# DLRM tower with three CIN layers: first layer-2 products split into two chunks of one tile, and the h2 and y steps of odd pairs moved from layer 1 into layer 2

**Profiler page.** One profiled execution on the slowest core, in us unless ns is written; L12 is line 12 of the kernel. 1 busy time (PEld: TensorE's weight loads), 2 busy tenths in 40 slices (PEclk: granted clock), 3 DMA queues, 4 the chain that ended last, 5 costly groups with the idle time before them and its releaser, 6 DMA issues.

```text
span 360.9 us, 4142 instructions
## 1 busy us (share of the span) xinstructions
PE 305.0 (85%) x1638; PEld 138.0 (38%) x1638; DVE 287.0 (80%) x141; ACT 89.1 (25%) x167; POOL 235.4 (65%) x236
## 2 busy tenths in 40 slices
PE   0029859399997999899989998999899989999990
PEld 0019523033333435344333353434343544432370
DVE  1000599399999999999979999999699999968800
ACT  1001021511108003701180019001620171014020
POOL 4757757897675977897759778977493029306600
PEclk9999969969999999999999999999999999999996
DMA  6407995967990897199507996779259865000000
GB/s 233 108 5 239 411 389 160 395 256 250 403 385 4 317 428 295 20 373 417 233 2 272 165 352 251 257 273 413 100 194 243 308 284 229 4 2 0 0 2 0
DMA packets 21413, 78.25 MB, mean 217 GB/s; under 512 B 10545, under 2 KB 15409, under 8 KB 17170
## 3 DMA queue, kind: packets, MB, share of 16 engines
q1 hardware_dynamic: 10322, 75.35, 55.9%
q10 hardware_dynamic: 6976, 1.58, 2.2%
q0 software_dynamic: 4096, 1.06, 2.0%
HBM read 76.39 MB, written 1.57 MB: 216 GB/s over the span
## 4 chain that ended last, share of the span: by engine, by line
PE 59%; DVE 15%; DMA 11%; issue 6%; POOL 4%; ACT 2%; SPq 1%; ACTq 0%; DVEq 0%
PE acc L614 48%; DMA x0sh_own<-x_scratch 8%; DVE x0sh_shared L555 5%; DVE ring L531 4%; POOL gath L303 4%; DVE ring L545 3%; PE x_ps L614 3%; PE aux L735 2%; DMA x_scratch<-x_t 2%; PE aux L635 1%; DVE x0sh_shared L560 1%; ACT x_ps L373 1%; PE aux L716 1%; PE aux L722 1%; DMA gath<-table,rows_sb 1%
## 5 line engine op out<-in xcount | busy, mean ns | idle before, releaser
L614 PE MATMUL acc<-ring,w_sb 128*64 128x512 f32 x640 | 147.6, 612 | 11.4 <-DVE ring L531 7.4
L303 POOL DMA_INDIRECT gath<-table,rows_sb x128 | 121.3, 948 | 43.4 <-issue 34.6
L333 POOL TENSOR_TENSOR x0sh_own<-x0sh_own,x_sb 128x1024 f32<-128x1024 f32 x34 | 79.5, 2374 | 41.8 <-ACT x_sb L373 41.8
L545 DVE TENSOR_TENSOR ring<-x0sh_own,x_ps 128x2048 f32<-128x2048 f32 x48 | 106.2, 2290 | 0.0
L614 PEld LDWEIGHTS acc<-ring,w_sb 128*64 128x64 f32 x640 | 54.0, 141 | 93.7 <-issue 70.4
L614 PE MATMUL acc<-x0sh_own,w_sb 128*64 128x512 f32 x336 | 74.7, 594 | 0.0
L560 DVE TENSOR_TENSOR x0sh_own<-x0sh_own,x_ps 128x2048 f32<-128x2048 f32 (+1 forms) x30 | 65.6, 2251 | 0.0
L531 DVE TENSOR_TENSOR ring<-x0sh_own,aux 128x2048 f32<-128x2048 f32 x16 | 36.0, 2289 | 35.2 <-DMA x0sh_own<-x_scratch 29.7
L373 ACT ACTIVATE x_ps<-acc 64x512 f32<-64x512 f32 x62 | 35.3, 570 | 78.7 <-PE acc L614 67.2
L614 PEld LDWEIGHTS acc<-x0sh_own,w_sb 128*64 128x64 f32 x336 | 25.5, 137 | 43.7 <-issue 41.5
L545 DVE TENSOR_TENSOR ring<-x0sh_shared,x_ps 128x2048 f32<-128x2048 f32 x16 | 36.0, 2291 | 0.4 <-PE acc L614 0.4
(11 more groups left out here) (51 smaller groups left out, 117.2 us busy)
## 6 DMA issues: line engine op xcount, KB each, us to landing
x0sh_own<-x_scratch SPq DMA_DIRECT2D x23, 2048.0 KB, 15.7
x0sh_shared<-x_scratch SPq DMA_DIRECT2D x8, 2048.0 KB, 7.7
x0rep<-x_scratch SPq DMA_DIRECT2D x8, 512.0 KB, 7.6
gath<-table,rows_sb POOLq DMA_INDIRECT x128
x0sh_own<-x_scratch SPq DMA_DIRECT2D x2, 1024.0 KB, 7.9
w_sb<-w SPq DMA_DIRECT2D x2, 512.0 KB, 5.5
x_scratch<-x_t ACTq DMA_DIRECT2D x8, 128.0 KB, 2.0
x0far<-x_scratch SPq DMA_DIRECT2D x8, 128.0 KB, 8.2
```

The lines of the kernel that those rows point to most:

```text
L303: pool.indirect_dma_start(out=gath[p % 2][:, D * jj:D * jj + D], out_offset=None, in_=table, in_offset=bass.IndirectOffsetOnAxis(ap=rows_s ...
L333: nc.gpsimd.tensor_tensor(chunk, chunk, x2_sb[:], ALU.mult).then_inc(p2_pool, 1)
L545: nc.vector.tensor_tensor(ring[:, turn % RING, :, :], x0_chunks(q, GC * g, GC), x1_bc, ALU.mult).then_inc(ring_ready, 1)
L614: last = nc.tensor.matmul(to[64 * t:64 * t + 64, :], w, prod[:, TILE * t:TILE * t + TILE], start=start, stop=stop)
```

**Timings so far.**

- time, median of 3 runs: 362.23 us (362.2 to 365.03)
- profiled execution, its own time: 363.27 us
- its span: 360.9 us
- mean granted TensorE clock: 0.972
- PE, TensorE matmul, busy: 305.0 us (85%)
- DVE, VectorE, busy: 287.0 us (80%)
- ACT, ScalarE, busy: 89.1 us (25%)
- POOL, GpSimd, busy: 235.4 us (65%)
- chain that ended last, by engine: PE 59%, DVE 15%, DMA 11%, issue 6%

**Reference program.**

```python
def _L0_rec_ref(embeddings, W0, W1, W2):     # M = 32 fields, D = 16 columns, 64 channels a layer
    x0 = embeddings
    xk = x0
    outs = []
    for W in (W0, W1, W2):
        xk = jax.nn.relu(jnp.einsum('bmd,bhd,mhk->bkd', x0, xk, W))
        outs.append(jnp.sum(xk, axis=2))
    return jnp.concatenate(outs, axis=1)
e = jnp.stack([tbl_0[ids[:, 0]], ..., tbl_31[ids[:, 31]]], axis=1)      # 512 x 32 x 16
z = _L0_rec_ref(e, L0_rec_W0, L0_rec_W1, L0_rec_W2)
h = jnp.concatenate([z, dense_ctx], axis=1)                             # 512 x 208
h = jnp.maximum(h @ W_top1 + b_top1, 0.0)                               # 512
h = jnp.maximum(h @ W_top2 + b_top2, 0.0)                               # 256
y = h @ W_top3
```

**Change tried.** The products of the shared buffer (chunks 12 to 15) were made in two steps, one for each tile of 512 columns over all four chunks. Now the two steps by tile cover chunks 12 and 13 only, and chunks 14 and 15 become one more step of both tiles, ahead of the other VectorE chunks of layer 2. In odd pairs but the last, TensorE's h2 goes from ahead of layer 1's third group to ahead of layer 2's fourth group, and y from ahead of the fifth to ahead of the seventh group of layer 2; ScalarE finishes h2 behind the copy of the transposed x0. Waits are changed to fit.

```diff
--- before.py
+++ after.py
@@ -168,11 +168,11 @@
 
             if p == NP - 1:
                 return ((12, 1), (13, 1), (14, 2), (0, 2), (4, 2), (6, 2), (10, 1))
-            return ((0, 2), (4, 2), (6, 2), (10, 1 if p == NP - 2 else 2))
+            return ((14, 2), (0, 2), (4, 2), (6, 2), (10, 1 if p == NP - 2 else 2))
 
         def late_dve_chunks(p):
 
-            return dve_chunks(p)[2:] if p == NP - 2 else ()
+            return dve_chunks(p)[3:] if p == NP - 2 else ()
 
         def dve_steps(p):
 
@@ -181,7 +181,7 @@
         def p2_dve_until(p, c):
 
             done = sum(dve_steps(n) for n in range(p))
-            if c >= NC - LC and p < NP - 1:
+            if NC - LC <= c < NC - GC and p < NP - 1:
                 return done + 2
             late = [n for n, (first, count) in enumerate(dve_chunks(p)) if first <= c < first + count]
             return done + dve_steps(p) - len(dve_chunks(p)) + late[0] + 1
@@ -481,9 +481,10 @@
                     if i >= 2:
                         act.wait_ge(y_ready, i - 1)
                 if q == 1 and i:
+                    act.wait_ge(h1_ready, i)
+                if p == NP - 1:
                     finish_h2(i - 1)
                     act.wait_ge(h2_ready, i)
-                    act.wait_ge(h1_ready, i)
                 if p + 1 < NP:
                     act.wait_ge(x0_copied, p + 2)
                     copy_rep(p + 1)
@@ -498,6 +499,8 @@
                     continue
                 if p == NP - 1:
                     layer2_done(p - 1)
+                if q == 1 and i and p + 1 < NP:
+                    finish_h2(i - 1)
                 if q == 1 and i:
                     finish_y(i - 1)
                 layer2_done(p)
@@ -550,8 +553,8 @@
                     dve.wait_ge(x2_ready, 2 * p + t + 1)
                     if p == NP - 1:
                         continue
-                    half = x0sh_shared[:, :, TILE * t:TILE * t + TILE]
-                    x2_half = x2_ps[:, TILE * t:TILE * t + TILE].unsqueeze(1).broadcast_to([P, LC, TILE])
+                    half = x0sh_shared[:, 0:GC, TILE * t:TILE * t + TILE]
+                    x2_half = x2_ps[:, TILE * t:TILE * t + TILE].unsqueeze(1).broadcast_to([P, GC, TILE])
                     nc.vector.tensor_tensor(half, half, x2_half, ALU.mult).then_inc(p2_dve, 1)
                 for c, n in dve_chunks(p):
                     if (c, n) in late_dve_chunks(p):
@@ -626,10 +629,8 @@
                 if p:
                     pe.wait_ge(x0_copied, p)
                 i = p // 2 - 2
-                if i >= 0 and p % 2 == 0:
+                if i >= 1:
                     pe.wait_ge(y_ready, i)
-                if i >= 0 and p % 2:
-                    pe.wait_ge(h2_ready, i + 1)
                 for jh in range(2):
                     for t in range(2):
                         last = nc.tensor.matmul(x0_ps[64 * t:64 * t + 64, P * jh:P * jh + P],
@@ -761,8 +762,8 @@
                         fold_z2(i - 1)
                     if p == 0 and g == 1:
                         transpose_x0(1)
-                    if q == 1 and i and g == 2:
-                        pe.wait_ge(x0_copied, min(p + 2, NP))
+                    if p == NP - 1 and g == 2:
+                        pe.wait_ge(x0_copied, NP)
                         mlp_h2(i - 1)
                     layer1_group(p, g)
                 if p + 1 < NP:
@@ -778,10 +779,11 @@
                     if n == 3 and q == 0 and i:
                         pe.wait_ge(ring_ready, layer0_turn(p + 1, G0 - 1) + 1)
                         mlp_h1(i - 1)
-                    if n == 4 and q == 1 and i:
-                        pe.wait_ge(x0_copied, min(p + 3, NP))
-                        if p + 1 < NP:
-                            pe.wait_ge(ring_ready, layer0_turn(p + 1, G0 - 1) + 1)
+                    if n == 3 and q == 1 and i and p + 1 < NP:
+                        pe.wait_ge(x0_copied, p + 3)
+                        pe.wait_ge(ring_ready, layer0_turn(p + 1, G0 - 1) + 1)
+                        mlp_h2(i - 1)
+                    if n == (6 if p + 1 < NP else 4) and q == 1 and i:
                         mlp_y(i - 1)
                     layer2_group(p, n)
             fold_z01(NB - 1)
```

**After the run.** Faster: a run takes 1.5% less time than it did.

The changed kernel takes 358.76 us (median; 357.13 to 359.51) against 363.39 us for the kernel before beside it: ratio 0.9854, 95% interval 0.9816 to 0.9892. A second comparison, further down, gave 0.9894 (0.9854 to 0.9934) with medians of 358.71 and 363.19 us. So it is 1.1 to 1.5% faster, about 4.5 us (the two intervals together reach from 0.7 to 1.8%). The profiled execution has a span of 356.2 us (before: 360.9).

A forecast was written before the change was run, and what follows sets the result against it. Near layer 1's end TensorE and VectorE were taken to work at nearly the same pace, TensorE pacing each even pair; pair 6's 2.9 us lead, carried to the end, made 362.2 - 2.9 = 359.3 us, range 356.6 to 362.6.

The forecast's parts named there:

- The gate: Ahead of layer 2: ScalarE's accumulator release lets the split move the start by only about 0.4 us per pair, 5.5 behind eviction.
- The path pair by pair: TensorE's layer 2 was to start about 3.7, 2.2, 4.5 and 2.9 us earlier in pairs 3 to 6.
- the step from pair 4 to pair 5: Lead of TensorE's layer 2 was to grow from 2.2 us in pair 4 to 4.5 in pair 5.
- its 29.3 us: TensorE's need behind pair 3, 187.1 to 216.57 us; plus 1.98 and the 5.5 gate it made 36.8, above VectorE's 35.3.
- The middle's ceiling of 6.0 us: VectorE's idle 2.99 us in pair 3 and 3.01 in pair 5, 6.0 us, as the most the middle can win.
- The sum: Whole kernel: the end gains pair 6's lead of 2.9 us, 362.2 - 2.9 = 359.3 us.
- within 1%: Outcome for the whole kernel's time, chance 0.60, against 0.33 for faster and 0.07 for slower by over 1%.
- The way to a slower kernel: Loads behind the moved h2 bind; pairs 3 and 5 each lose 1.98 us, about 366; slower by over 1% had 0.07.
- VectorE's work the same: On VectorE, the change was to leave the amount of work unchanged; no size was given.

**Why the prediction was right, and where it was not.**

**The cause of the measured 4.5 us, stated outright.** Two things together brought TensorE to layer 2 of pair 6 3.65 us earlier (a pair is a block of 64 samples; the time is counted from VectorE's first layer-2 product of pair 1). The split of the first products made the gap between layer 1's first eviction (ScalarE's first copy of the finished accumulator) and layer 2's first matmul 5.43 us in every pair instead of 5.8 to 6.3. The move took h2 (a matmul step of the MLP, 1.98 us) out of layer 1 of odd pairs, a stretch at whose end VectorE had stood idle for TensorE's result, 3 us each in pairs 3 and 5, and put it into the following stretch, where VectorE set the pace and TensorE could take it on at less cost. VectorE's idle time in the middle went from 6.4 to 2.8 us. From its products of pair 1 to those of pair 6 VectorE needs 179.3 us instead of 182.6, that is 3.3 less (3.6 of idle time less 0.3 for the added instruction in each pair), and the last 0.4 of the 3.65 is TensorE starting 4.25 instead of 4.63 us behind the products of pair 6. With the split alone the kernel was 1.4 us faster (ratio 0.9958), with the move alone 2.0 us by the ratio and 2.7 by medians (0.9946, interval 1.0 to 2.9 us). The one trace with the move alone shows only 0.70 us of that by pair 6; where the rest lies is open, and so is, by the times, whether the two parts do more than add.

**The gate: right.** The prediction held that the products would come out about 2 us earlier but that ScalarE's release of the accumulator would let only about 0.4 us of it through, with a gap of 5.5 us. The gap is 5.43 us, and the wait ahead of layer 2 carries the name of the release (3.6 us in 6 times) instead of the products' (8.0 us). With the accumulator released earlier in the kernel before, nothing changed (0.9986, interval 0.9958 to 1.0013), so the products held TensorE there.

**The path pair by pair: right in its shape, small in one term.** Forecast were leads of TensorE's layer 2 over the kernel before of 3.7, 2.2, 4.5 and 2.9 us in pairs 3 to 6; the trace has 3.94, 2.35, 5.34 and 3.65. The swing, with h2's 1.98 us won in an odd pair and partly given back in the next, was foreseen. The term that was too small is the step from pair 4 to pair 5, forecast at 2.3 us and measured at 3.0. Of it, 1.98 is h2 and 0.39 the shorter gap in pair 5, about the 2.3 forecast; 0.43 more lies at the transposition in layer 2 of pair 4, which had come late for want of gathers and now starts 1.76 instead of 2.19 us behind layer 2's first matmul; the last 0.2 was not resolved. (The forecast's sum has layer 2 of pair 3 start at 187.1 us; the trace has 187.25, and its 29.3 us are right with that.)

**The middle's ceiling of 6.0 us: right as a ceiling.** The forecast took VectorE's two idle stretches of 3 us as the most that could be won. By pair 6 the lead is 3.65. The idle time that is left (0.95, 0.37 and 1.49 us) lies at the same place, ahead of the first layer-2 products, but in pairs 4, 5 and 6.

**The sum: 359.3 us forecast, 358.76 measured.** Beside the 0.75 us in pairs 3 to 6, the spans differ by 0.37 us ahead of pair 1 and 0.6 us behind the start of the last matmuls, of which the sum had nothing; the first of these is within the scatter of the traces. The likeliest of the three outcomes was named as "within 1%"; at 1.1 to 1.5% it was the faster one. The time was closer than the saving (2.9 us forecast, 4.5 measured), and that is luck: the forecast subtracted too little from 362.2 us, while the kernel before, measured beside the changed one, took 363.4, so two misses of 1.2 and 1.7 us nearly cancelled.

**The way to a slower kernel: not taken, and not empty.** It had the loads behind the moved h2 bind, 1.98 us lost in each of two odd pairs. In the changed kernel they start at 192.63 us, earlier than before (194.80), the first lands 5.6 us before it is wanted, and VectorE does not wait for them. But in a kernel with the change that also released the accumulator earlier and left out every second gather, the loads were what stopped VectorE, for 2.96 us in pair 4 and 0.77 in pair 6.

**What came to light behind the prediction.** It treated two engines. Three have nearly the same length in a pair: VectorE's products 35.2 us, TensorE's matmuls with their gap 35.7 and 36.9 us by turns (182.94 to 219.80 to 255.53 has the longer one first), and GpSimd's products, sums and gathers 34.5 us; the chain of store and loads is close behind. Taking away the wait that ends last ahead of layer 2 (the release) in the changed kernel won nothing (360.06 us): TensorE's waits for GpSimd grew from 1.6 to 6.2 us, but that edit also handed GpSimd its input 0.8 us later, so what the release alone is worth is not shown. Taking away half the gathers alone won nothing either (358.7 us): the release's waits grew from 3.7 to 4.7 us. With the split alone, the transposition in layer 2 of pair 4 waited 1.6 us for gathers that came only 0.5 us earlier than before. In that step the lead fell from 1.85 to 0.89 us, which is more than half of what the lead in pair 6, 1.3 us, falls short of the 3 us reckoned from the shorter gaps.

The prediction called VectorE's work the same. It is one instruction more in a pair, and the rows show that this is too small to matter. Two products of 1024 elements start 2.26 us before what follows them (73.60 to 75.86), one of 2048 elements 2.20 us before (75.86 to 78.06): 0.06 us for the second instruction. The Trainium skill, page "VectorE: DVE Perf Modes", section "The TRN2 errata — SBUF-src ops pay a fixed extra latency per instruction", says that the extra latency of operands in SBUF shows between instructions, once for each of them, and advises tiles of 512 elements or more. At 1024 elements this trace agrees that the price is small.

**What to carry to other kernels.**

When two engines take turns as the pace-setter, move an engine's work out of the stretch in which the other one waits for it, and carry the lead through the next stretches before summing: here, with the move alone, 1.98 us moved showed as 2.15 us in one pair and as 0.18 in the next. Before shortening what a wait names, look for what else ends just before it (the accumulator's release came 0.4 us ahead of the products), for that is all the shortening can win. And where several engines are each busy for 34 to 35 us of a period of 35 to 37 us, expect one removed wait to come back under another name, and judge by a time measured from a fixed point of the trace and not by the wait that vanished.

**What the runs showed of the hardware.**

- Stores of 128 and 64 KB issued by ScalarE landed in 1.9 to 2.9 us, wherever the traces have their landing, when their issue began 0.03 to 1.3 us ahead of that of a 2 MB load by SyncE, and in 7.3 to 9.6 us when it began 0.07 to 1.04 us behind it (eight stores, in the two kernels with the change and the earlier release). Three that began ahead but whose issue lasted 1.5 to 1.7 us, past the end of the load's, took 8.2 to 8.6 us.
- GpSimd spends 0.94 us on the issue of each gather of 128 rows and, within a run of them, starts one every 1.25 us, so 16 of them are 20 us of a pair's 35. Its product of 128x1024 float32 takes 2.38 us, VectorE's 1.22.
